# The shift of the combine weights is added on TensorE, and the operations of a pipeline step are put in another order

### Which function is being tuned?

```python
logits = jnp.einsum('bsd,etd->bset', rms_norm(x, gamma_x), rms_norm(slot_embeds, gamma_slot))
dispatch = jax.nn.softmax(logits, axis=1)                            # over the 256 tokens
slots = jnp.einsum('bsd,bset->betd', xn, dispatch)
processed = jax.nn.gelu(slots @ w1, approximate=False) @ w2
combine = jax.nn.softmax(logits.reshape(b, s, e * t), axis=-1)       # over the 512 slots
out = jnp.einsum('bnd,bsn->bsd', processed.reshape(b, e * t, d), combine)
```

### What does the change do?

The logits stay in their PSUM banks with the accumulation left open. Once the token peaks are turned, four matmuls (one for each chunk of slots) by ones in bf16 add the shift onto the logits there, in place of the one matmul into bank 7. ScalarE takes the exponential of the PSUM banks directly, so VectorE's subtraction and its buffer are gone. The logits of the next sequence now wait until the combine exponential of the last one has read the banks. The rest of the diff moves calls within the steps of TensorE, GpSimd and VectorE; no other operation changes. The diff is whole but for the lists of semaphore names and the removed buffer:

```diff
@@ -1542,8 +1541,6 @@
         peak_turned = banks[:, 7, 0:T // 2].bitcast(BF16)
         token_turned = banks[:, 7, T // 2:T // 2 + P // 2].bitcast(BF16)
 
-        shift_rows = banks[:, 7, T:2 * T]
-
         with nc.Block() as block:
 
             @block.sync
@@ -1593,10 +1590,10 @@
                     def slot_logits(half):
                         pe.wait_ge(S["xn_cols_ready"][uf], nf + 1)
                         if b:
-                            pe.wait_ge(S["minus_logits_ready"][ub], (nb * 2 + ub) * SC + SC)
+                            pe.wait_ge(S["combine_ready"][ub], nb + 1)
                         for s in (2 * half, 2 * half + 1):
                             last = pe.matmul(by_slot(s), slot_cols[:, s * P:(s + 1) * P], xn_cols[uf][:, :],
-                                             start=(s % 2 == 0), stop=(s % 2 == 1), skip_group_check=True)
+                                             start=(s % 2 == 0), stop=False, skip_group_check=True)
                         last.then_inc(S["by_slot_ready"][uf], 1)
 
                     def hidden(c):
@@ -1673,10 +1670,13 @@
                         pe.transpose(token_turned[0:NT, :], token_peak[uf][:, :], ident_bf[:, :]
                                      ).then_inc(S["token_peak_turned"][uf], 1)
 
-                    def spread_shift():
+                    def shift_logits():
                         pe.wait_ge(S["token_shift_ready"][uf], nf + 1)
-                        pe.matmul(shift_rows, ones_bf[0:NT, :], token_shift[uf][:, :, :].rearrange("c j p -> c (j p)"),
-                                  start=True, stop=True).then_inc(S["shift_spread"][uf], 1)
+                        shift = token_shift[uf][:, :, :].rearrange("c j p -> c (j p)")
+                        for s in range(SC):
+                            last = pe.matmul(by_slot(s), ones_bf[0:NT, :], shift,
+                                             start=False, stop=True, skip_group_check=True)
+                        last.then_inc(S["by_slot_shifted"][uf], 1)
 
                     def turn_shares(half):
                         pe.wait_ge(S["shares_ready"][uf], nf * 2 + half + 1)
@@ -1694,7 +1694,7 @@
                         pe.wait_ge(S["processed_ready"][ub], nb + 1)
                         pe.wait_ge(S["combine_ready"][ub], nb + 1)
                         if f:
-                            pe.wait_ge(S["shifted_ready"][uf], nf * 2 + uf + 1)
+                            pe.wait_ge(S["token_shift_ready"][uf], nf + 1)
                         for j in range(NT):
                             for s in range(SC):
                                 last = pe.matmul(banks[:, 7, j * N129:(j + 1) * N129],
@@ -1731,31 +1731,32 @@
                     if a:
                         keep_busy(0 if f else 1)
                         attention()
+                    if b:
+                        process(1)
                     if f:
                         turn_chunk_peak()
                     if b:
-                        process(1)
                         process(2)
                     if f:
                         turn_token_peak()
+                    if b:
+                        process(3)
                     if a:
                         keep_busy(0 if f else 1)
                         turn_attention()
-                    if b:
-                        process(3)
                     if f:
-                        spread_shift()
+                        turn_shares(0)
+                        shift_logits()
                     if a:
                         keep_busy(1)
                         attention_out()
                     if f:
-                        turn_shares(0)
                         turn_shares(1)
+                    if b:
+                        mix()
                     if e:
                         keep_busy(8 if not a else 2 if not f else 0)
                         turn_xb()
-                    if b:
-                        mix()
                     if f:
                         make_slots()
 
@@ -1823,8 +1824,8 @@
                                        ).then_inc(S["dispatch_ready"][uf], 1)
 
                     def combine_exponentials():
-                        act.wait_ge(S["shifted_ready"][uf], nf * 2 + uf + 1)
-                        act.activation(combine[uf][:, :, :], shifted[uf][:, :, :], ACT.Exp, scale=-1.0
+                        act.wait_ge(S["by_slot_shifted"][uf], nf + 1)
+                        act.activation(combine[uf][:, :, :].rearrange("p (b c) t -> p b (c t)", b=2), LT, ACT.Exp
                                        ).then_inc(S["combine_ready"][uf], 1)
 
                     def slot_columns():
@@ -1934,16 +1935,16 @@
                                            ).then_inc(S["rstd_a"][ua], 1)
 
                     if a:
+                        add_bias()
                         root_mean_squares()
-                        add_bias()
+                    if "C" in parts:
+                        normal_b()
+                    if f:
+                        keep_rows()
                     if e:
                         normal_e()
-                    if f:
-                        keep_rows()
                     if "G" in parts:
                         gather(*at(3))
-                    if "C" in parts:
-                        normal_b()
                     if a:
                         normal_a()
                         ca.close()
@@ -2105,12 +2106,6 @@
                                           token_turned[0:NT, :].unsqueeze(1).to_broadcast([NT, NT, P]),
                                           ALU.mult).then_inc(S["token_shift_ready"][uf], 1)
 
-                    def shift_chunks():
-                        dve.wait_ge(S["shift_spread"][uf], nf + 1)
-                        dve.tensor_tensor(shifted[uf][:, :, :], minus_logits[uf][:, :, :],
-                                          shift_rows.unsqueeze(1).to_broadcast([P, SC, T]), ALU.subtract
-                                          ).then_inc(S["shifted_ready"][uf], 1)
-
                     def sum_a():
                         dve.wait_ge(S["wout_ready"][ua], na * 2 + ua + 1)
                         dve.wait_ge(S["xb_bias_ready"][ua], na + 1)
@@ -2165,34 +2160,32 @@
                         taken_e = stats_e()
                     if f:
                         negate(0)
-                        negate(1)
+                    if e:
+                        spread_e(taken_e)
                     if a:
                         scale_keys()
                     if f:
-                        negate(2)
+                        negate(1)
                     if a:
                         positive_keys()
                         query_rows()
                     if f:
+                        negate(2)
                         negate(3)
-                    if e:
-                        spread_e(taken_e)
+                    if a:
+                        heads_apart()
+                        head_sums()
                     if f:
                         pair_chunks()
-                    if a:
-                        head_sums()
-                        heads_apart()
+                    if e:
+                        normalise_e()
                     if f:
                         chunk_peaks()
-                    if e:
-                        normalise_e()
                     if a:
                         attention_norms()
+                        inverse_norms()
                     if f:
                         token_peaks()
-                    if a:
-                        inverse_norms()
-                    if f:
                         inverted0 = inverse_sums(0)
                     if a:
                         attention_rows()
@@ -2202,7 +2195,6 @@
                         cf.close()
                         token_shifts()
                         normalise_shares(1, inverted1)
-                        shift_chunks()
                     if a:
                         sum_a()
                         taken_a = stats_a()
@@ -2212,11 +2204,11 @@
                     if b:
                         inverse_weights()
                         sum_b()
+                        taken_b = stats_b()
                     if a:
                         normalise_xn()
                         normalise_xc()
                     if b:
-                        taken_b = stats_b()
                         spread_b(taken_b)
 
                 pipeline(dve, step)
```

More of the change, by code:

```diff
@@ L1473, in two_layer_kernel @@
         slot_sums = bufs("slot_sums", [P, SC])
-        shifted = bufs("shifted", [P, SC, T])
         dispatch = bufs("dispatch", [P, NT, SLOTS])
@@ L1492, in two_layer_kernel @@
             k_rows_ready v_rows_ready kv_heads_ready xc_ready xn_ready xn_cols_ready by_slot_ready slot_exps_ready
-            shares_ready token_peak_ready dispatch_ready token_shift_ready shift_spread combine_ready
```

(3 more changed lines are left out.)

### Where does the old version spend its time?

One profiled execution on the slowest core, in us unless ns is written; L12 is line 12 of the kernel. 1 busy time (PEld: TensorE's weight loads), 2 busy tenths in 40 slices (PEclk: granted clock), 3 DMA queues, 4 the chain that ended last, 5 costly groups with the idle time before them and its releaser, 6 DMA issues.

```text
span 645.8 us, 14520 instructions
## 1 busy us (share of the span) xinstructions
PE 584.2 (90%) x3719; PEld 476.4 (74%) x3720; DVE 455.8 (71%) x1583; ACT 396.4 (61%) x947; POOL 273.3 (42%) x528
## 2 busy tenths in 40 slices
PE   4499999999753999999887999999999999999985
PEld 3478889888643999999634677777777777777763
DVE  4789999999443554555347678888888888887751
ACT  3489888899622444444213667766776776677761
POOL 2223677775754211221144335545545444453300
PEclk9699999999885999999989999999999999999999
DMA  5081122112116887777100000000000000000000
GB/s 159 25 264 58 57 67 81 55 51 78 38 50 200 242 235 238 234 237 232 31 15 11 0 10 17 18 16 16 15 10 16 12 12 16 16 18 10 9 9 16
DMA packets 39170, 46.72 MB, mean 72 GB/s; under 512 B 5152, under 2 KB 30816, under 8 KB 39136
## 3 DMA queue, kind: packets, MB, share of 16 engines
q1 hardware_dynamic: 35232, 39.24, 19.5%
q0 software_dynamic: 3328, 6.82, 3.9%
q10 hardware_dynamic: 576, 0.26, 0.1%
HBM read 34.58 MB, written 7.80 MB: 66 GB/s over the span
## 4 chain that ended last, share of the span: by engine, by line
PE 46%; DVE 1%; ACT 1%; issue 1%; POOL 1%; DMA 0%; POOLq 0%; DVEq 0%; ACTq 0%
PE banks L1657 9%; PE banks L1609 9%; PE banks L1700 5%; PE banks L1598 4%; PE banks L1708 4%; PE banks L1589 3%; PE banks L1566 2%; PE banks L1688 2%; PE banks L1643 2%; PE banks L1623 1%; PE banks L1579 1%; PE banks L1631 1%; PE banks L1678 1%; DMA y_got<-sorted_y,y_idx 0%; PE banks L1673 0%
## 5 line engine op out<-in xcount | busy, mean ns | idle before, releaser
L490 ACT ACTIVATE gate<-banks,b_cols 128x128 f32<-128x128 f32 x156 | 44.5, 368 | 57.8 <-PE banks L463 57.8
L463 PE MATMUL banks<-xg_cols,w 128*128 128x128 f32 x624 | 77.6, 278 | 0.3 <-ACT xg_cols L497 0.3
L522 DVE SCALAR_TENSOR_TENSOR hidden<-banks,b_cols,gate 128x128 f32<-128x128 f32 x156 | 44.0, 344 | 43.6 <-ACT gate L490 34.7
L463 PEld LDWEIGHTS banks<-xg_cols,w 128*128 128x128 f32 x624 | 74.3, 195 | 0.7 <-issue 0.7
L1657 PE MATMUL banks<-ffn_w,act_cols 128*128 128x128 f32 x512 | 67.2, 280 | 1.4 <-ACT act_cols L1778 1.4
L1657 PEld LDWEIGHTS banks<-ffn_w,act_cols 128*128 128x128 f32 x512 | 60.7, 192 | 4.8 <-ACT act_cols L1778 3.0
L1609 PE MATMUL banks<-slots_cols,ffn_w 128*128 128x512 f32 x128 | 60.4, 595 | 1.1 <-ACT slots_cols L1832 1.1
L548 POOL DMA_DIRECT2D xg<-sorted_x x40 | 21.8, 546 | 79.6 <-PE banks L472 62.3
L1778 ACT ACTIVATE act_cols<-banks 128x512 f32<-128x512 f32 x64 | 38.2, 599 | 19.3 <-PE banks L1609 19.1
L453 PE MATMUL banks<-w,hidden 128*128 x312 | 41.3, 275 | 0.5 <-DVE hidden L522 0.5
L1039 POOL DMA_INDIRECT sorted_x<-stage,slot_now x28 | 34.9, 1245 | 12.1 <-issue 12.1
(11 more groups left out here) (247 smaller groups left out, 1575.1 us busy)
## 6 DMA issues: line engine op xcount, KB each, us to landing
w<-w_dram SPq DMA_DIRECT2D x39, 512.0 KB, 4.4
xg<-sorted_x POOLq DMA_DIRECT2D x40, 64.0 KB, 3.8
sorted_y<-y_rows SPq DMA_DIRECT2D x39, 64.0 KB, 3.2
x_in_rows<-x_dram SPq DMA_DIRECT2D x16, 128.0 KB, 2.2
x_res<-x_dram SPq DMA_DIRECT2D x16, 128.0 KB, 2.1
xa<-normed SPq DMA_DIRECT2D x16, 128.0 KB, 2.0
out_dram<-final SPq DMA_DIRECT2D x16, 128.0 KB, 1.8
stage<-normed SPq DMA_DIRECT2D x14, 128.0 KB, 2.1
```

The source lines that it names most:

```text
L463: last = pe.matmul(bank(u, k, c * P, (c + 1) * P), w1[parity][u][:, lo:lo + P], xg_cols[u][:, :], start=True, stop=True)
L490: act.activation(gate[u][:, c, :], bank(u, 2, c * P, (c + 1) * P), ACT.Sigmoid, bias=b1_cols[:, bass.ds(e1 * GC + XC + c, 1)]).then_inc(ga ...
L522: last = dve.scalar_tensor_tensor(hidden[u][:, c, :], bank(u, 1, c * P, (c + 1) * P), b1_cols[:, bass.ds(e1 * GC + c, 1)], gate[u][:, c, : ...
```

### How fast was the old version?

| what | before |
|---|---|
| median of three runs | 648.09 us |
| profiled execution, its own time | 647.47 us |
| its span | 645.8 us |
| TensorE busy (matmul) | 584.2 us (90%) |
| TensorE weight loads | 476.4 us (74%) |
| VectorE busy | 455.8 us (71%) |
| ScalarE busy | 396.4 us (61%) |
| GpSimd busy | 273.3 us (42%) |
| mean granted TensorE clock | 0.965 |

### Faster or slower?

The kernel now needs 0.88% more time.

The changed kernel takes 653.52 us (median of four runs, 653.09 to 654.66), against 648.05 us for the kernel before. The medians differ by 5.5 us, 0.8%; the ratio, taken over the runs of both, is 1.0088 with a 95% interval from 1.0068 to 1.0106. The changed kernel is slower.

A forecast was written before the change was run, and what follows sets the result against it. The prediction took TensorE to bound the second layer's full steps: 648.1 + 5.3 (added matmuls) - 1.5 (new order) - 0.2 (pipeline end) = 651.7 us. It predicted 651.5 us, range 648.4 to 653.8 us.

The forecast's parts named there:

- The bound: Full steps of the second layer: TensorE busy all 17.80 us, so its added columns move the end, VectorE's spared work does not.
- The price of a matmul: Shift on TensorE: 0.11 to 0.12 us per 256 bf16 columns, so three more matmuls cost about 0.33 us per step.
- The number of steps: Second layer's pipeline: three added matmuls charged in 16 steps, +5.3 us, though about 14 were counted as full.
- The gain from the new order: Turn of the attention rows: weights loaded ahead behind a process group, 0.1 us per step back, -1.5 us.
- earlier queries and keys buy nothing: Start of the process groups: stays bound to the fourth GELU, so earlier queries and keys gain nothing.
- The end of the pipeline: Pipeline's end: four shift matmuls and turns of the shares take nearly the time of the subtraction in its place, -0.2 us.
- The other side: New order closes more short gaps, 0.5 us per step, 8 us against 5.3 us, for 645.4 us; faster by over 0.2%: 0.12.

### Why the prediction came out as it did: the cost was right, the gain was not

**The bound was right, and it is the main cause.** The kernel got slower because TensorE, which has no pause in a full step, does three more matmuls in each. The forecast was that TensorE has no pause in a full step of the second layer, so that its added columns move the end and VectorE's saved work does not. A step of 17.82 us became 18.19 us with TensorE busy throughout, while VectorE lost 20.4 us of work over the kernel and gave nothing back in these steps. With the new arithmetic alone, in the old order, the kernel took 652.86 us against 647.75 us, with steps of 18.15 us. That is 0.33 us of the 0.37 us per step, and 13 full steps of +0.37 us make 4.8 us of the 5.5 us measured; the 0.7 us left are no more than the executions of one kernel differ by (653.09 to 654.66 us), and the traces show as much outside the changed part: the second layer began 1.46 us later in one trace of the changed kernel than in that of the kernel before, with a lower clock in layer 0, whose code the change leaves alone. With four further bf16 matmuls added to the changed kernel the step grew by another 0.43 us.

**The price of a matmul was right.** Forecast was 0.11 to 0.12 us for 256 bf16 columns and 0.33 us for three more; one matmul took 0.21 us up to the next operation, four took 0.54 us, so three cost 0.33 us. Doubling the group gave 0.108 us for each matmul of 254 columns. By the Trainium skill, "TensorE: Matmul & The Clock Gate", section "Back-to-back issue gap", an isolated matmul at the full clock takes its columns over 2.4 GHz plus 2.5 ns up to the next; that is an estimate of 0.108 us for 254 columns, and the trace agrees. The same section has other spacings for a long stream of matmuls with weight loads, 81 ns for 128 columns and 131 ns for 512; a straight line between them gives an estimate of about 0.10 us for 254 columns, which the trace does not bear out.

**The number of steps was too high.** The forecast charged the three matmuls in 16 steps, 5.3 us, though it counted about 14 full ones. The traces show 13 equal full periods, and the last two shorter steps with logits grew by nothing together (17.16 and 16.59 us before, 17.40 and 16.31 us now). By 0.33 us and 13 periods the term is 4.3 us, 1.0 us less.

**The gain from the new order was the step that failed.** The forecast took back 0.1 us per step, 1.5 us in all, for weights loaded ahead of the turn of the attention rows. That turn did get shorter, from 0.27 us to 0.22 us, but the turns of the shares, which took 0.87 us in one piece, now take 0.53 and 0.44 us: a pause of about 0.1 us stands between their first half and the shift that now follows it. The net of the order is +0.04 to +0.05 us per step, a small loss in place of a gain. This term is off by 1.5 + 0.5 = 2.0 us. That this equals the distance between the 651.5 us forecast and the 653.5 us measured is in part luck: the steps charged in excess (1.0 us) stand against what was measured outside the full steps (0.7 us) and the gain at the end (0.2 us), which the step ahead of it took back. The cut between the two halves is not what costs: with both halves together ahead of the shift the kernel took 653.45 us, with steps of 18.19 us as before. What makes these pauses stays open: no run was made on them.

**That earlier queries and keys buy nothing was right.** The first group of matmuls for the processed slots starts 0.05 us after the fourth GELU of the hidden layer ends, before and after.

**The end of the pipeline was right in itself.** There the four shift matmuls and the turns of the shares were to take nearly the time of the subtraction, for 0.2 us less. The last step with logits lost its wait for the subtraction and got shorter by 0.21 us up to the mix; but the step ahead of it got longer by 0.24 us, so the end gave nothing back.

**The other side did not come.** The forecast named an order that closes 0.5 us of gaps per step. The new order with the old arithmetic took 656.66 us: the mix then comes to TensorE before VectorE's subtraction is done and waits for it in 15 steps, 0.33 us in a full one. With the subtraction gone that wait is gone, and the order then costs 0.04 us per step: it gains nothing.

**The clock in the first steps was not in the forecast, and it is in both kernels.** In the first steps TensorE pauses three times for 0.4 to 0.7 us within 3 us. Behind these pauses the granted clock fell to 0.50 in one trace of the changed kernel and stayed at 1.00 in the other, 2.5 us apart, while it fell in the trace of the kernel before too (to 0.63 from 354 to 357 us). By the Trainium skill, the same page, section "What's actually happening", the lower clock is the default and activity of the array releases it; the traces agree as far as they go, since with one filler matmul in one of those pauses the clock stayed at 1.00 behind it and the kernel took 651.68 us. As one trace without the filler kept its clock too, a single trace with it does not prove the filler's part.

### What carries over to other kernels?

Where one engine is busy in the whole of a repeated step, price a change by that engine alone: the 1.2 us operation removed on VectorE was worth nothing here, and three small matmuls of 0.11 us cost their full 0.33 us in each step. Charge it in as many steps as the trace shows to be full. Don't count short gaps between operations as gains of a new order unless the operation that will follow is seen to start without one, since here one gap closed by 0.05 us and another of 0.1 us opened. When one trace and the timed runs differ by more than the effect, compare periods of the steady steps first and the mean clock next.

### What had not been expected of the hardware

The granted clock fell to one half in the first steps behind pauses of TensorE of no more than 0.67 us, in one execution of the changed kernel, and did not fall behind pauses of 0.72 us and less in another: stretches of 34.30 us and 36.80 us for the same program. With four more matmuls behind the shift, the one trace has the longest fall of all, to 0.50 still from 360 to 366 us, and 3.2 us more in the stretch; the fall began ahead of the added matmuls, and whether they made it longer is open. And some groups of matmuls on TensorE are followed by about 0.1 us of pause even where the input was ready for long: the attention's output matmuls took 0.55 us up to the next group, for four matmuls of 0.107 us each, whether turns of the shares or the mix followed, while the turns of the second half of the shares took 0.44 us up to the mix, with no pause.
